# Counting both masks in VectorE's conversion, splitting two weights on VectorE, and loading three weights into the context's place

## The diff under test

Both masks are counted by VectorE's conversion itself (`accum_out`), and ScalarE's counting copies are gone; VectorE copies the first mask to one more pair, GpSimd the second. The second conversion comes after chunk 12 instead of 7, and the product that spreads each count moves: the first ahead of the third key chunk, the second into unit 0. GpSimd weighs the second batch entry's queries ahead of its mask copies. ScalarE scales seven weights, after units 4, 6, 8, 10, 12, 14, 16; the last two are scaled and split on VectorE in two passes each. Weights 4 to 6 are loaded into `ctx_in` once the values are made, weights 7 and 8 into the staging places 0 and 1.

```diff
 W_SCALE = 64.0
-STAGED = 4
+STAGED, BORROWED = 4, 3
 RSQRT_SEED = float(0x5f375a86 - 0x40000000 - 0x00400000)
 EPS = 1e-5
 LO_BY_POOL = (1, 3, 5)
-SCALE_AFTER = (4, 6, 8, 11, 13, 15)
+SCALE_AFTER = (4, 6, 8, 10, 12, 14, 16)
 BESIDE_AHEAD = 2
...
         mask1_copied = sems("mask1_copied", 1)[0]
-        w_loaded = sems("w_loaded", STAGED)
+        w_loaded = sems("w_loaded", NE)
         block = ctx.enter_context(nc.Block())
...
 
+
+        def staged(e):
+
+            if STAGED <= e < STAGED + BORROWED:
+                at = 2 * HID * (e - STAGED)
+                return ctx_in[:, :, :].rearrange("p b n -> p (b n)")[:, at:at + 2 * HID].rearrange("p (m n) -> p m n", m=2)
+            return w_raw[:, e % (STAGED + BORROWED), :, :]
 
...
             def load_weights(e):
-                sp.dma_start(w_raw[:, e % STAGED, :, :], d["w"][e, :, :, :]).then_inc(w_loaded[e % STAGED], 16)
+                sp.dma_start(staged(e), d["w"][e, :, :, :]).then_inc(w_loaded[e], 16)
 
...
             for e in range(3, NE):
-                if e >= STAGED:
-                    sp.wait_ge(s["w_split"], e - STAGED + 1)
+                if e == STAGED:
+                    sp.wait_ge(s["v_made"], NCH * B)
+                if e >= STAGED + BORROWED:
+                    sp.wait_ge(s["w_split"], e - STAGED - BORROWED + 1)
                 load_weights(e)
...
 
-            def count_masked(b, p):
+            def make_any_row(b):
 
                 act.wait_ge(s["mask1_made" if b else "mask0_made"], 1)
-                nc.scalar.activation(keys[MROW:ROWS, b, p, 0:NK], keys[MROW:ROWS, b, 0, 0:NK], ACT.Copy,
-                                     accum_out=masked[MROW:ROWS, b:b + 1]).then_inc(s["mask_counted"], 1)
-
-            def make_any_row(b):
-
-                act.wait_ge(s["mask_counted"], b + 1)
                 act.wait_ge(s["early_loaded"], 16)
                 nc.scalar.activation(any_row[MROW:ROWS, b, :], row_mask[MROW:ROWS, :], ACT.Copy,
                                      scale=masked[MROW:ROWS, b:b + 1]).then_inc(s["any_row_done"], 1)
 
             def scale_weights(e):
-                act.wait_ge(w_loaded[e % STAGED], 16 * (e // STAGED + 1))
-                w = w_raw[:, e % STAGED, :, :].rearrange("p m n -> p (m n)")
+                act.wait_ge(w_loaded[e], 16)
+                w = staged(e).rearrange("p m n -> p (m n)")
                 nc.scalar.activation(w, w, ACT.Copy, scale=W_SCALE).then_inc(s["w_scaled"], 1)
...
             store_k0_hi(1)
-            count_masked(0, HP - 1)
             make_any_row(0)
...
                 store_k1(c)
-            count_masked(1, 1)
-            make_any_row(1)
             for c in range(NCH - 1):
...
                                      ACT.Exp).then_inc(s["exps_done"], 1)
+                if u == 0:
+                    make_any_row(1)
                 if u in SCALE_AFTER:
...
                     mm.then_inc(s["queries_placed"], 1)
+            spread_any(0)
             pe.wait_ge(ctx0_loaded[2], 16)
             make_k(0, 2, k0_bank[2])
             pe.wait_ge(s["ctx_pad_set"], 1)
             pe.wait_ge(s["wv_loaded"], 16)
             make_v(0, 0)
-            spread_any(0)
 
...
                     pe.wait_ge(k1_placed, 64)
-                    pe.wait_ge(mask1_copied, 1)
-                    pe.wait_ge(s["mask_counted"], B)
+                if g in (CHUNKS + NCH, CHUNKS + 2 * NCH):
+                    pe.wait_ge(mask1_copied, (g - CHUNKS) // NCH)
                 if g == 1:
                     pe.wait_ge(s["queries_stored"], 4)
-                if g == HP - 1:
-                    pe.wait_ge(s["mask_counted"], 1)
                 if g >= 2:
...
                     turn_max(0)
-            pe.wait_ge(s["any_done"], 1)
-            keep_clock(4, pv)
-            spread_any(1)
             g = HALF_CHUNKS + 2
...
 
-                for i in range(3 if u < 2 else 2):
+                for i in range(3 if u in (1, 3) else 2):
                     if g < B * CHUNKS:
                         score_chunk(g)
                         g += 1
+                    if i == 1 and u == 0:
+                        spread_any(1)
                     if i == 0 and u >= 2:
...
             def up(e):
-                pe.wait_ge(s["w_split"], e + 1)
+                if e < len(SCALE_AFTER):
+                    pe.wait_ge(s["w_split"], e + 1)
+                else:
+                    pe.wait_ge(s["w_split_late"], e - len(SCALE_AFTER) + 1)
                 if e == 0:
...
             dve.wait_ge(mask_loaded[0], 16)
-            nc.vector.tensor_scalar(keys[MROW:P, 0, 0, 0:NK], mask_raw[MROW:P, 0, :], 0.0, None,
-                                    ALU.is_equal).then_inc(s["mask0_made"], 1)
+            nc.vector.tensor_scalar(keys[MROW:P, 0, 0, 0:NK], mask_raw[MROW:P, 0, :], 0.0, 0.0, ALU.is_equal, ALU.add,
+                                    accum_out=masked[MROW:P, 0:1]).then_inc(s["mask0_made"], 1)
             store_k0_lo(1)
             dve.wait_ge(s["mask0_made"], 1)
-            nc.vector.tensor_copy(keys[MROW:ROWS, 0, 1:HP - 1, 0:NK],
-                                  keys[MROW:ROWS, 0, 0:1, 0:NK].to_broadcast([NR, HP - 2, NK]))\
+            nc.vector.tensor_copy(keys[MROW:ROWS, 0, 1:HP, 0:NK],
+                                  keys[MROW:ROWS, 0, 0:1, 0:NK].to_broadcast([NR, HP - 1, NK]))\
                 .then_inc(s["mask0_spread"], 1)
...
                     merge_max(g // HALF_CHUNKS)
-                if g == 7:
+                if g == HALF_CHUNKS:
                     dve.wait_ge(mask_loaded[1], 16)
-                    nc.vector.tensor_scalar(keys[MROW:P, 1, 0, 0:NK], mask_raw[MROW:P, 1, :], 0.0, None,
-                                            ALU.is_equal).then_inc(s["mask1_made"], 1)
-                if g == HALF_CHUNKS + 1:
+                    nc.vector.tensor_scalar(keys[MROW:P, 1, 0, 0:NK], mask_raw[MROW:P, 1, :], 0.0, 0.0,
+                                            ALU.is_equal, ALU.add,
+                                            accum_out=masked[MROW:P, 1:2]).then_inc(s["mask1_made"], 1)
+                if g == HALF_CHUNKS + 2:
                     make_any(1)
                 if g in (2 * HALF_CHUNKS + 6, 3 * HALF_CHUNKS + 6):
                     sum_heads(g // HALF_CHUNKS - 2)
-            def scale_weights(e):
-                dve.wait_ge(w_loaded[e % STAGED], 16 * (e // STAGED + 1))
-                w = w_raw[:, e % STAGED, :, :]
-                nc.vector.tensor_scalar(w, w, W_SCALE, None, ALU.mult).then_inc(s["w_scaled_late"], 1)
-
-            scale_weights(len(SCALE_AFTER))
+            def split_weights(e):
+
+                dve.wait_ge(w_loaded[e], 16)
+                w = staged(e)
+                nc.vector.tensor_scalar(w_pair[:, e, :, 0, :], w, W_SCALE, None, ALU.mult).then_inc(s["w_hi_late"], 1)
+                dve.wait_ge(s["w_hi_late"], e - len(SCALE_AFTER) + 1)
+                nc.vector.scalar_tensor_tensor(out=w_pair[:, e, :, 1, :], in0=w, scalar=W_SCALE,
+                                               in1=w_pair[:, e, :, 0, :], op0=ALU.mult,
+                                               op1=ALU.subtract).then_inc(s["w_split_late"], 1)
+
+            split_weights(len(SCALE_AFTER))
             divide(0)
             sum_heads(2)
             divide(1)
             for e in range(len(SCALE_AFTER) + 1, NE):
-                scale_weights(e)
+                split_weights(e)
             dve.wait_ge(s["bias_folded"], 1)
...
             pool.wait_ge(s["k1_lo_made"], NCH)
-            pool.wait_ge(s["mask1_made"], 1)
-            nc.gpsimd.tensor_copy(keys[MROW:ROWS, 1, 2:HP, 0:NK],
-                                  keys[MROW:ROWS, 1, 0:1, 0:NK].to_broadcast([NR, 2, NK])).then_inc(mask1_copied, 1)
-            pool.wait_ge(mask1_copied, 1)
             weigh_queries(1, 0, HP, s["qrs_a_made"])
             weigh_queries(1, HP, PAIRS, s["qrs_made"])
             pool.wait_ge(s["qrs_made"], B)
+            pool.wait_ge(s["mask1_made"], 1)
+            nc.gpsimd.tensor_copy(keys[MROW:ROWS, 1, 1, 0:NK], keys[MROW:ROWS, 1, 0, 0:NK]).then_inc(mask1_copied, 1)
+            pool.wait_ge(mask1_copied, 1)
+            nc.gpsimd.tensor_copy(keys[MROW:ROWS, 1, 2:HP, 0:NK],
+                                  keys[MROW:ROWS, 1, 0:1, 0:NK].to_broadcast([NR, 2, NK])).then_inc(mask1_copied, 1)
+            pool.wait_ge(mask1_copied, 2)
             for p in (HP, HP + 2):
...
             pool.wait_ge(s["bias_split"], 1)
-            for e in range(NE):
-                w = w_raw[:, e % STAGED, :, :]
-                if e < len(SCALE_AFTER):
-                    pool.wait_ge(s["w_scaled"], e + 1)
-                else:
-                    pool.wait_ge(s["w_scaled_late"], e - len(SCALE_AFTER) + 1)
+            for e in range(len(SCALE_AFTER)):
+                w = staged(e)
+                pool.wait_ge(s["w_scaled"], e + 1)
                 nc.gpsimd.tensor_copy(w_pair[:, e, :, 0, :], w).then_inc(s["w_hi_done"], 1)
```

(4 more changed lines are left out.)

## What the kernel has to compute

```python
x = x + jnp.tanh(g_xattn[0]) * attention(layernorm(x), ctx, ctx, mask, ...)
scores = jnp.where(mask[:, None] == 0, jnp.float32(-1000000000.0), scores)
...
x = x + jnp.tanh(g_ffn[0]) * ffn(layernorm(x), ...)
up = jnp.einsum('th,ehi->tei', xf, up_w) + up_b
hact = jax.nn.gelu(up, approximate=False)
eo = jnp.einsum('tei,eih->teh', hact, down_w) + down_b
combined = jnp.einsum('teh,te->th', eo * 0.1, w)     # w: normalized top 2 of sigmoid(xf @ gate_w + bias)
```

## The kernel as it stood

| | |
|---|---|
| time, median of 3 runs | 92.44 us (92.38 to 92.68) |
| time of the profiled execution | 92.52 us |
| its span on the slowest core | 90.2 us (cores: 87.4 to 90.2) |
| PE, DVE, ACT, POOL busy | 88%, 75%, 62%, 64% |
| largest shares of the chain that ended last | PE 62%, DVE 22%, DMA 7% |
| DVE, reads of the maxima, L766 | 48, 31.0 us |
| POOL, low parts of the weights, L985 | 9, 19.6 us |
| POOL, high parts of the weights, L983 | 9, 10.3 us |

### One profiled run, no edit

One profiled execution on the slowest core, in us unless ns is written; L12 is line 12 of the kernel. 1 busy time (PEld: TensorE's weight loads), 2 busy tenths in 40 slices (PEclk: granted clock), 3 DMA queues, 4 the chain that ended last, 5 costly groups with the idle time before them and its releaser, 6 DMA issues.

```text
span 90.2 us, 2662 instructions; the slowest of 8 cores (87.4 to 90.2 us)
## 1 busy us (share of the span) xinstructions
PE 79.2 (88%) x1091; PEld 61.4 (68%) x1091; DVE 67.9 (75%) x150; ACT 55.9 (62%) x102; POOL 58.0 (64%) x47
## 2 busy tenths in 40 slices
PE   5968799999679699799999999999998599999940
PEld 5955589987578356466656666778668389988830
DVE  4724755499997898679987999559846777997961
ACT  4103089739698564879879989985840059995000
POOL 7430000999999999996995899999999202435000
PEclk9999999999999999999999999999999999999997
DMA  1999999998999999201543606510000000000001
GB/s 47 147 240 263 337 181 201 216 206 122 365 300 194 209 217 334 71 24 44 200 127 134 214 2 231 182 58 7 0 0 7 0 0 0 7 0 0 0 0 25
DMA packets 5221, 11.08 MB, mean 123 GB/s; under 512 B 593, under 2 KB 2865, under 8 KB 5210
## 3 DMA queue, kind: packets, MB, share of 16 engines
q1 hardware_dynamic: 5066, 10.85, 46.2%
q10 hardware_dynamic: 144, 0.07, 0.3%
HBM read 7.79 MB, written 0.06 MB: 87 GB/s over the span
## 4 chain that ended last, share of the span: by engine, by line
PE 62%; DVE 22%; DMA 7%; issue 3%; SPq 2%; ACT 0%
PE ring L501 11%; PE pv L554 11%; DVE max_part L766 10%; PE st L534 9%; DMA ctx_in<-in_ctx 7%; PE st L654 6%; PE ring L671 4%; PE st L424 4%; DVE w_raw L810 2%; PE st L415 2%; PE misc L415 2%; DVE keys L801 2%; PE pv L671 2%; PE misc L671 2%; DVE misc L789 2%
## 5 line engine op out<-in xcount | busy, mean ns | idle before, releaser
L766 DVE TENSOR_REDUCE max_part<-ring 112x1 f32<-112x512 f32 (+1 forms) x48 | 31.0, 677 | 4.2 <-PE ring L501 4.1
L379 ACT ACTIVATE probs<-st 128x896 f32<-128x896 f32 x24 | 21.9, 915 | 6.3 <-PE st L534 6.1
L501 PE MATMUL ring<-keys,qrs 121*112 121x512 f16 (+1 forms) x48 | 18.8, 394 | 2.9 <-DVE max_part L766 2.8
L985 POOL TENSOR_TENSOR w_pair<-w_raw,w_pair 128x1024 f16<-128x1024 f32 x9 | 19.6, 2174 | 0.7
L554 PE MATMUL pv<-probs,v_ext 128*32 128x112 f32 (+1 forms) x384 | 14.2, 265 | 0.1
L534 PEld LDWEIGHTS st<-qrs,keys 121*128 121x128 f16 x192 | 11.6, 101 | 3.0 <-issue 0.9
L534 PE MATMUL st<-qrs,keys 121*128 121x112 f16 x192 | 13.5, 213 | 0.0
L983 POOL CAST w_pair<-w_raw 128x1024 f16<-128x1024 f32 x9 | 10.3, 1140 | 2.2 <-ACT w_raw L336 2.2
L554 PEld LDWEIGHTS pv<-probs,v_ext 128*32 128x32 f32 (+1 forms) x384 | 8.6, 109 | 3.9 <-issue 3.1
L937 POOL COPY keys<-keys 57x3000 f16<-57x3000 f16 x2 | 5.4, 2684 | 9.1 <-DVE qrs L754 9.0
L501 PEld LDWEIGHTS ring<-keys,qrs 121*112 121x112 f16 x48 | 6.1, 128 | 7.5 <-DVE max_part L766 3.8
(11 more groups left out here) (130 smaller groups left out, 118.2 us busy)
## 6 DMA issues: line engine op xcount, KB each, us to landing
w_raw<-in_w SPq DMA_DIRECT2D x9, 512.0 KB, 4.1
keys<-k_pair SPq DMA_DIRECT2D x4, 375.0 KB, 7.2
keys<-k_pair SPq DMA_DIRECT2D x8, 128.0 KB, 4.6
mask_raw<-in_mask SPq DMA_DIRECT2D x2, 375.0 KB, 5.8
ctx_in<-in_ctx SPq DMA_DIRECT2D x1, 750.0 KB, 9.6
ctx_in<-in_ctx SPq DMA_DIRECT2D x2, 256.0 KB, 5.4
keys<-k_pair SPq DMA_DIRECT2D x4, 119.0 KB, 3.6
late<-in_late SPq DMA_DIRECT2D x1, 287.0 KB, 5.3
```

The lines of the kernel that those rows point to most:

```text
L379: nc.scalar.activation(probs[:, u % NPROB, :, :], st[:, u % 2, :, 0:UW], ACT.Exp).then_inc(s["exps_done"], 1)
L501: nc.tensor.matmul(ring[0:QW, g % 2, 0:width(c)], qrs[0:ROWS, b, p, :, :].rearrange("r h q -> r (h q)"), keys[0:ROWS, b, p, chunk(c)], sta ...
L766: nc.vector.tensor_reduce(max_part[:, b * PAIRS + p, c:c + 1], ring[0:QW, g % 2, 0:width(c)], AX.X, ALU.max).then_inc(s["max_read"], 1)
L985: nc.gpsimd.tensor_tensor(w_pair[:, e, :, 1, :], w, w_pair[:, e, :, 0, :], ALU.subtract).then_inc(s["w_split"], 1)
```

## Forecast, written ahead of the run

VectorE's reads of the score maxima bound it up to 36 us, then TensorE, then the short operations behind the attention. Terms: -0.1 + 0.5 + 0.3 - 0.4 = +0.3 us, to 92.75 us; range 91.6 to 93.9 us.

## Timing with the edit

New time over old: 1.029, so slower.

The changed kernel took 94.34 us (94.29 to 95.42, 4 runs), the kernel before 92.41 us (91.69 to 92.68, 4 runs): ratio 1.029, 95% interval 1.022 to 1.037. It is slower, by 1.93 us between the medians. In some executions of any kernel the cores of one die run longer at a lower granted clock; the times given for the experiments are medians of the other executions, with their number, and the ratios are taken from these as well.

A forecast was written before the change was run, and what follows sets the result against it.

The forecast's parts named there:

- The direction: Whole kernel: slower by over 0.3% at chance 0.46, faster by over 0.3% at 0.36, within 0.3% at 0.18.
- The term for VectorE's splits: End of attention: the last split may end about 0.3 us later than the two scalings it replaces, delaying the projection: +0.3 us.
- the one for the start: Start: waiting for the second batch's keys absorbs late start and gain alike: 0 to -0.2 us, summed as -0.1.
- ScalarE's seventh scaling: Middle: it stands between unit 16's exponential and the copy TensorE's next tiles need, which comes about 0.5 us later: +0.5 us.
- The second norm: After the attention: GpSimd finishes before this norm, one of whose steps took 0.58 us against about 0.2: -0.4 us.
- The wait of 0.35 us at the first spread: Start, ahead of the last key chunk: TensorE waits about 0.35 us for the first mask count's row from ScalarE.
- The strongest way to the other side: The second batch's keys land 0.8 us earlier and the splits hide: 91.8 us; no chance of its own given.

## Review

### Why the prediction was wrong

The changed kernel took 94.34 us against 92.41 us; forecast were 92.75 us, 91.6 to 93.9 us, as the sum of four terms (added up, 92.74). The direction was the likelier one, and two terms held. The term for VectorE's splits was too small by a factor of nearly five, and the one for the start left out a hole that the change makes on TensorE.

The main cause of the measured outcome is contention between VectorE and GpSimd at the end of the attention. VectorE now splits two weights there in two passes each, while GpSimd still splits its seven, and where two passes meet, one lasts until the other has ended. With GpSimd held back during those splits, the stretch from the fourth turn of the maxima (L513) to the end of the attention took 13.18 or 13.19 us on all eight cores; in the changed kernel it took 14.58 us on most, before the change 12.73 us. That is 1.40 us of the 1.85. The second of the two passes took 1.23 us with GpSimd idle and 3.04 us beside it. The Trainium skill, "SBUF — State Buffer", section "Who interferes with whom", states that a VectorE instruction with two SBUF inputs contends with a GpSimd instruction that reads SBUF, and calls the contention for the ports they share an exclusive lock. The trace agrees: the pass of 3.04 us ended 1.08 us after the GpSimd pass it met, near the 1.23 us that it takes alone.

Point by point:

- **ScalarE's seventh scaling, +0.5 us: right.** The copy that TensorE's tiles need came late, and TensorE waited 0.58 us. With the weight half alone on the kernel before, where the last pass ran free of GpSimd, the stretch was 13.18 us: +0.45 us. It does not simply add to the splits, though. With ScalarE's last four scalings each moved one unit earlier, the changed kernel's stretch fell by 1.6 us, below the 13.18 us: the wait for the copy was gone, and VectorE's last split took 0.69 + 1.94 us in place of 1.35 + 3.04.
- **VectorE's splits, "may end about 0.3 us later": the failed step.** Measured +1.40 us. The forecast saw that one scaling took 0.69 us alone and 2.63 us beside GpSimd, and still allowed the split 0.3 us. What it left out is which GpSimd passes would be running beside the split. GpSimd's weighing of the queries now stands ahead of its mask copies and waits 4.2 to 5.8 us for the second count; the copies then push its weights from 37.9 to 42.4 us on core 3. With the weight half alone, GpSimd had ended its splits at 61.2 us on that core, and the same two splits cost nothing beyond the 0.45 us of ScalarE's copy. The mask half and the weight half each cost little at the end of the attention; together they collide.
- **The second norm, -0.4 us: right**, -0.36 us in the mean of the cores in the changed kernel and with the weight half alone. GpSimd is done before the norm, and none of its short steps took longer than its likes.
- **The start, 0 to -0.2 us, because the transfer of the second batch's keys "absorbs the late start and the gain alike": wrong.** The second turn of the maxima came 0.84 us later in the mean of the cores, 0.53 us later between the cores that ended last. The wait of 0.35 us at the first spread came out as said on two cores (0.39 us) only. On three it was 0.65 to 0.69 us, and on three 1.33 or 1.34 us, where the row waited for VectorE's conversion; with its count that takes 1.71 us in place of 0.94. The forecast also said that the second conversion leaves the place where it held TensorE up, and gave its new place no cost. There it stands between two reads of the maxima, and TensorE waits 1.22 us for the second of them, where its longest wait around there was 0.53 us before. Between the first and the second turn three cores had taken 9.54 or 9.55 us; after the change every core took at least 10.54 us. The wait for the second batch's keys was there before, on five of the eight cores, but it made this stretch longer than 9.55 us by only 0.1 to 0.5 us on three of them, 0.8 and 1.5 us on the other two, too little to absorb the late start and the hole together. With the conversion and the first spread put back, TensorE waited 1.04 us at the same place for the second count's row, which ScalarE makes behind the first exponential, and the second turn still came at 37.51 us. With that row put back ahead of unit 0 as well it came at 36.35 us, against 36.33 us before the change. So all three moves together account for the delay; how it divides among them is not shown, as the row was not put back by itself.
- **What the forecast did not see:** two of eight cores were granted only about half the clock (0.58 and 0.53) from 31.3 to 34.9 us in the profiled execution, behind this hole on TensorE, and took 11.92 and 12.07 us between the turns. As the slowest core sets the time, one such core is enough; one of the two was the last to end. Such a fall came on some cores in the profiled executions of four other kernels with that row behind the first exponential, and on none in two more. With the row put back no core fell between 31 and 35 us in the one execution profiled. But with the weight half alone, where row and conversion stand as before, one core was granted 0.54 from 38 to 40 us, behind a wait of 2.45 us for the keys. So the cause is not shown.
- **The strongest way to the other side**, that the keys land 0.8 us earlier and the time falls to 91.8 us: the first half happened and was worth nothing. The last transfer of the second batch's keys landed at 35.60 us on the latest core, 36.38 us before (34.28 and 34.79 us in the mean), but TensorE came to them only 0.4 to 3.0 us after they had landed, on every core.

Left open: 0.27 of the 1.84 us between the two profiled executions lie outside the marks read here. Putting GpSimd's copies back ahead of its weighing by itself was not tried, nor the mask half alone, nor the row of the second count put back by itself. Giving GpSimd all nine splits again, or holding it back, only moved the collision into the second norm, for 97.95 and 102.80 us.

### What to carry to other kernels

Work taken from GpSimd and given to VectorE is only gained when their passes don't meet. Lay both timelines side by side, shift GpSimd's by every wait that the change puts ahead of it, and price each VectorE pass that overlaps as if it waited for the end of GpSimd's. Where a wait is to absorb a delay, compare the two in size on every core before counting on it, and price the new place of an operation that moves as well as the old one.

### What the runs showed of the hardware

- A VectorE step on one value a partition, with two inputs in SBUF, took 0.22 us alone and 2.04 us beside GpSimd's split pass of 2.12 us; a norm of such steps on the critical path is the worst place for GpSimd to be busy.
- The conversion of 64x1500 int32 to float16 took 0.94 us on VectorE, and 1.71 + 0.08 us with its count, with GpSimd idle in both. Copying its result (57x1500, float16) to three pairs took 1.72 us, to two 0.94 us.
- After a wait of 7.64 us TensorE's next 72 matmuls took 5.83 us in place of 3.73; a hole of 1.22 us, with several short ones behind it, was followed by a granted clock of 0.53 (the lower of its two levels, 1.2 GHz, for most of it) from 31.3 to 34.9 us on core 7. Six other cores had the same hole in the same execution and kept 1.00. What tells them apart is open.
- On core 5 the 16 matmuls behind the wait of 0.39 us at the first spread took 3.23 us, where the same ones took 1.05 + 1.16 us before, though the granted clock reads 1.00 in both; on core 0 they took 1.95 us after a wait of 1.33 us. This too is open.
